# First attention of a fused transformer step: GpSimd adds the returned mixture rows by pairs of tiles, and VectorE takes projected rows ahead of the row sums

## The diff under test

Two things change. The additions of the returned rows move from VectorE to GpSimd, two tiles in one instruction (128x512 elements), ahead of the shift in the slots 3, 4, 7, 8, 11, 12, 15 and 16; the counts in the waits of SyncE and TensorE follow. On VectorE the projected rows of n-3 move from the end of slot n to between the maxima of n and the row sums of n-1.

```diff
-            RETURNED_FROM = 2
+            RETURNED_AT = {4 * (i // 2) + 3 + i % 2: i for i in range(NT // 4)}
 # sync_program
-                            sp.wait_ge(added1, 4 + 2 * max(0, 4 * b + 2 * w - 2))
+                            sp.wait_ge(added1, 4 + 2 * max(0, 2 * b + w - 1))
 # gpsimd_program
+                def add_rows(i):
+                    a_ = acc[:, NT // 2 + 2 * i:NT // 2 + 2 * i + 2, :]
+                    pool.wait_ge(got1_in[i % 2], (2 * K1 + 1 + i // 2) * 16)
+                    pool.tensor_tensor(a_, a_, got[:, i % 2, :, 0, :], ALU.add).then_inc(added1, 1)
+                    pool.wait_ge(added1, 4 + 2 * i + 1)
+                    pool.tensor_tensor(a_, a_, got[:, i % 2, :, 1, :], ALU.add).then_inc(added1, 1)
+
                 def slot(n, items):
                     b, t = n // TPB, n % TPB
+                    if n in RETURNED_AT:
+                        add_rows(RETURNED_AT[n])
                     if t in (1, 2) and b + 1 < NB:
                         keys_apart(pool, b + 1, t - 1)
 # tensor_program
-                            pe.wait_ge(added1, b + 1 if b < 4 else 4 + 2 * (b - 3) * TPB)
+                            pe.wait_ge(added1, 4 + 2 * (b - 3) * K1)
 # vector_program
-                def add_rows(j):
-                    w, t = j // 2 % 2, j % 2
-                    a_ = acc[:, 4 * TPB + j, :]
-                    dve.wait_ge(got1_in[w], (2 * K1 + 1 + j // 4) * 16)
-                    dve.tensor_tensor(a_, a_, got[:, w, t, 0, :], ALU.add).then_inc(added1, 1)
-                    dve.wait_ge(added1, 4 + 2 * j + 1)
-                    dve.tensor_tensor(a_, a_, got[:, w, t, 1, :], ALU.add).then_inc(added1, 1)
-
-                    if 0 <= n - RETURNED_FROM < NT // 2:
-                        add_rows(n - RETURNED_FROM)
                     if live(n):
                         if n == 0:
                             dve.wait_ge(bias1_in, 32)
                         add_bias(n)
                         maxima(n)
+                    if live(n - 3):
+                        projected(n - 3)
                     if live(n - 1):
                         row_sums(n - 1)
                     for k in items:
                         item(k)
-                    if live(n - 3):
-                        projected(n - 3)
```

## The program it belongs to

```python
x = x + attn(moe1(x))            # attn: 64 sequences of 64 tokens, 16 heads of 16, relative bias, softmax
x = x + moe2(cond_attn(x))       # second attention, then 64 experts, 8 for each token

# in moe1: two routed experts for each token, and a shared one
y_sel = y_all[topk_idx, arange(T)[:, None], :]
y = (y_sel * topk_w[..., None]).sum(1)      # the two returned rows of a token
y = y + shared(x)
# in attn
attn = softmax(einsum('bhqd,bhkd->bhqk', q, k) / sqrt(dk) + bias)
out  = einsum('bhqk,bhkd->bhqd', attn, v) @ Wo.T
```

## Where the time went without the edit

| what | value |
|---|---|
| median time | 1669.7 us |
| the profiled execution: its own time, its span | 1671.76 us, 1670.0 us |
| whole span, busy: PE, DVE, ACT, POOL | 84%, 68%, 46%, 59% |
| 282 to 540 us (first attention), busy: PE, DVE, ACT, POOL | 209.9, 202.2, 109.0, 147.5 of 258 us |
| the same: granted TensorE clock, DMA share | 0.93, 0.73 |
| 312 to 408 us in three stretches of 32 us: DVE busy | 30.6, 29.9, 30.3 us |
| 408 to 504 us in three stretches of 32 us: DVE busy | 24.3, 21.9, 26.4 us |
| L1261 (projected rows added), first 14 starts | 311.8 to 413.8 us |
| L1261, next 13 starts | 421.1 to 518.5 us |
| DVE in 310 to 410 us: wait for TensorE ahead of the bias (L1233) | 3.2 us, 5 times |
| DVE in 425 to 525 us: the same wait | 18.6 us, 12 times |
| mean of one: bias L1233, maxima L1240, row sums L1252, reciprocal L1254 | 1219, 1220, 1209, 253 ns |
| mean of one: projected rows L1261, L1263, L1265 | 390, 428, 182 ns |
| mean of one on POOL: shift L1029, normalize L1035; keys L243 | 1900, 1901; 1997 ns |
| one set of four copies of item 7 (L1227) | 1.67 us |

### One profiled run, no edit

One profiled execution on the slowest core, in us unless ns is written; L12 is line 12 of the kernel. 1 busy time (PEld: TensorE's weight loads), 2 busy tenths in 40 slices (PEclk: granted clock), 3 DMA queues, 4 the chain that ended last, 5 costly groups with the idle time before them and its releaser, 6 DMA issues. The chain is left out here.

```text
span 1670.0 us, 35271 instructions
## 1 busy us (share of the span) xinstructions
PE 1395.2 (84%) x11924; PEld 1121.1 (67%) x11925; DVE 1139.9 (68%) x2697; ACT 760.5 (46%) x1346; POOL 982.0 (59%) x922
## 2 busy tenths in 40 slices
PE   6978995778887799999999999872099999889891
PEld 3768982555554477777777777652099988888891
DVE  6665783898775546879787787985045456667775
ACT  3333541444452355756667565552045544444450
POOL 4577775665653111365564746577357777767774
PEclk9989997998999899999999999996599999999996
DMA  9987562599972000021111212166766689998975
GB/s 279 286 255 230 179 205 78 165 263 264 267 208 72 27 1 1 21 84 47 57 68 43 81 49 71 55 224 252 182 194 197 204 266 294 284 286 285 294 230 189
DMA packets 193523, 281.23 MB, mean 168 GB/s; under 512 B 28515, under 2 KB 160240, under 8 KB 190582
## 3 DMA queue, kind: packets, MB, share of 16 engines
q1 hardware_dynamic: 145446, 155.12, 33.9%
q0 software_dynamic: 34560, 84.30, 14.2%
q10 hardware_dynamic: 13392, 40.11, 6.8%
HBM read 137.66 MB, written 152.25 MB: 174 GB/s over the span
## 5 line engine op out<-in xcount | busy, mean ns | idle before, releaser
L2392 POOL DMA_INDIRECT y_rows<-se_ys,se_yidx x320 | 324.4, 1014 | 135.8 <-issue 101.8
L1554 POOL DMA_INDIRECT x_slots<-wide,a_sidx x256 | 257.8, 1007 | 76.3 <-issue 70.8
L1541 POOL TENSOR_TENSOR flat<-flat,a_rs 128x512 f32<-128x512 f32 x64 | 70.0, 1093 | 239.9 <-DVE a_rs L2036 239.5
L2452 PE MATMUL ps<-w_up,se_xsT 128*128 x1280 | 161.4, 281 | 2.2 <-issue 1.1
L2433 PE MATMUL ps<-ident,se_xs 128*128 128x128 f32 x640 | 86.5, 280 | 88.4 <-DMA se_xs<-x_slots 87.3
L2452 PEld LDWEIGHTS ps<-w_up,se_xsT 128*128 128x128 f32 x1280 | 153.7, 197 | 4.7 <-issue 4.3
L2421 PE MATMUL ps<-wide,se_hT 128*128 x640 | 151.5, 380 | 0.8 <-ACT se_hT L2472 0.8
L2433 PEld LDWEIGHTS ps<-ident,se_xs 128*128 128x128 f32 x640 | 75.9, 145 | 101.2 <-issue 93.5
L2421 PEld LDWEIGHTS ps<-wide,se_hT 128*128 128x128 f32 x640 | 115.5, 190 | 13.4 <-issue 1.0
L1624 PE MATMUL ps<-w_up,flat 128*128 128x256 f32 x512 | 117.4, 382 | 4.4 <-ACT flat L1803 4.4
L1029 POOL TENSOR_TENSOR flat<-flat,a_mx 128x1024 f32<-128x1024 f32 x32 | 60.8, 1901 | 99.2 <-DVE a_mx L1240 99.2
(11 more groups left out here) (371 smaller groups left out, 3552.3 us busy)
## 6 DMA issues: line engine op xcount, KB each, us to landing
x_slots<-wide SPq DMA_DIRECT2D x50, 1032.0 KB, 14.5
se_xs<-x_slots SPq DMA_DIRECT2D x80, 516.0 KB
se_got<-y_rows ACTq DMA_DIRECT2D x56, 512.0 KB
wide<-x_slots SPq DMA_DIRECT2D x20, 516.0 KB
e_xr<-in_x SPq DMA_DIRECT2D x16, 512.0 KB, 6.4
w_up<-in_up SPq DMA_DIRECT2D x8, 1024.0 KB, 19.3
wide<-in_down SPq DMA_DIRECT2D x5, 1024.0 KB, 10.4
y_rows<-se_ys,se_yidx POOLq DMA_INDIRECT x320
```

What stands on the lines that cost most here:

```text
L1541: pool.tensor_tensor(pn[:, m % 2].rearrange("p j h k -> p h j k"), sc[:, m % 2, :, :, 0:S], rs[:, m % 2].rearrange("p (h j) -> p h j", h=2 ...
L1554: pool.indirect_dma_start(out=x_slots, out_offset=bass.IndirectOffsetOnAxis(ap=sidx[:, r % 2, t, k_:k_ + 1], axis=0), in_=stage[:, t, k_, ...
L2392: pool.indirect_dma_start(out=y_rows, out_offset=bass.IndirectOffsetOnAxis(ap=yidx[:, (w - 2) % TR, b:b + 1], axis=0), in_=ys[:, (w - 2) % ...
L2452: last = pe.matmul(z_bank[:, b * P:(b + 1) * P], xsT[:, (w - 1) % 2, b, c, :], w_up[:, bass.ds(e[b], 1), c, :].rearrange("p o m -> p (o m) ...
```

## Timing with the edit

The edit cost 1.7% of the run time.

The changed kernel takes 1702.0 us (median of 8 runs, 1697.3 to 1710.4), beside 1673.9 us for the kernel before (8 runs, 1669.6 to 1683.6). The ratio is 1.0168, 95% interval 1.0140 to 1.0197: 28 us slower, where 5 us were forecast.

The account below looks back on a forecast made before the run. VectorE was taken to bound the first attention in tiles 2 to 17, then TensorE and VectorE in turns. First half gains 2 us, blocks 4 to 6 lose 6, the end 2: +6, cut to +5, 1675 us, range 1662 to 1683.

Parts of the forecast that it names:

- The direction: Whole kernel: slower by over 0.3% was given a chance of 0.44, with VectorE waiting 1.5 us for a same-slot projection.
- The t = 3 slots: Slots with t = 3: VectorE waits 1.5 us for the projection, so a slot takes 8.1 us instead of 7.5.
- The t = 0 slots: Slots with t = 0: the copy TensorE's next item needs comes about 1.5 us later, 9.4 us instead of 7.9.
- The last block and the drain: End of the stage: row sums and items come later there too, losing some 2 us more.
- The first half: Blocks with returned rows: 31.4 us with additions against about 30.8 without, gaining about 0.5 us a block, 2 us.
- The blocks 4 to 6: Blocks without additions: each goes from 28.7 to about 30.8 us, losing 2.1 us each, 6 us.
- GpSimd's additions: On GpSimd: some 2.2 us for each pair of tiles, in slots where it waits for maxima; nothing counted on the path.
- The way to the other side: TensorE runs ahead, VectorE never waits for the projection: first half gains 11 us, 1659 us; faster by over 0.3%: 0.24.

## Review

### Why the direction was right and the size wrong

A slot handles one of the 32 tiles, and t is its place in a block of four. VectorE copies item 1 of the next block's queries, keys and values out of PSUM in a slot with t = 0, item 7 in one with t = 3.

**The main cause.** The kernel became 28 us slower (ratio 1.0168, 1.0140 to 1.0197) because VectorE takes the projected rows of tile n-3 ahead of the row sums and ahead of its copies out of PSUM, TensorE waits for those copies, and runs at the lower clock behind the waits. Between 300 and 540 us TensorE waited 17.1 us for item 1, where it had waited 7.7, and 13.8 us for item 7, for which it had not waited. With this reordering alone, and the returned rows left on VectorE, the kernel took 1706.1 us (1.0222); with the returned rows on GpSimd alone 1664.3 us (0.9973). Putting the projected rows back behind the copies in only those slots that have such copies gave 1666.8 us (0.9955).

**The direction: right, by a mechanism that holds, though it had a chance of only 0.44.** The prediction said that the projection a slot needs is made in that same slot, after maxima are over, so that VectorE would wait. In the changed kernel it waits 15.4 us, 11 times, between 310 and 410 us. With the projected rows between row sums and copies, so that the sums fill this time, the kernel took 1676.0 us (1.0021) and the t = 3 slots 6.9 us instead of 8.3: some 25 of the 28 us were gone. That run takes the row sums earlier too, so what the idle wait alone was worth isn't shown.

**The t = 3 slots, forecast at 8.1 us where they took 7.5: right.** Four of the six took 8.30 or 8.31 us (the other two hold more work of VectorE), and three took 7.51 or 7.52 with only the returned rows moved. They cost little: with the new order kept in the slots t = 1, 2 and 3, and undone at t = 0 and in the last block, the kernel took 1670.8 us (0.9990).

**The t = 0 slots, forecast at 9.4 us where they took 7.9: the failed step.** They took 9.85 to 12.7 us, 11.9 on average. The chain of waits was sized well: with five extra, unused matmuls in each of TensorE's two waits five of the seven took 8.95 to 9.03 us, at a granted clock of 1.00. VectorE's copy, forecast 1.5 us later, came 1.1 us later in one of these and 2.0 in one without the extra matmuls. The sum has no term for the other part: TensorE's clock falls behind its waits. In five of the seven slots TensorE waits twice for 2.4 us and more, in the other two 3.4 and 3.9 us ahead of the second item; the granted clock is 0.64 to 0.83, and four matmuls of that item take up to 3.78 us where they took 1.99, while VectorE waits for the scores behind them. The clock makes 17 us of the 26 us lost in the seven t = 0 slots of the trace; the same extra matmuls bring the whole kernel to 1687.3 us (1.0106). The profile before had the warning, in a t = 0 slot that took 9.5 us instead of 7.9 (L213 are four matmuls of the second item; start, duration, in brackets the wait before them and its releaser, the copy of item 1):

```profile
442.49 3.49 PE L213 MATMUL ps<-wide 128*128 128x512 f32 x4 [1.90 <-DVE wide L1219]
```

**The last block and the drain, forecast to lose some 2 us: failed too.** They lost 18.8 us in the trace: 4.8 in the slot of n = 28, one of the seven t = 0 slots, and 14.0 from slot 29 on, 58.7 us instead of 44.7. There the items are those of the second attention, and VectorE copies several of them; TensorE waited 4.3 us for one such copy, and the next eight matmuls took 3.78 us for each four (timeline of the changed kernel):

```profile
541.48 3.78 PE L1995 MATMUL ps<-w_up 128*128 128x512 f32 x4 [4.32 <-DVE a_v L2012]
545.94 3.78 PE L1995 MATMUL ps<-w_up 128*128 128x512 f32 x4 [0.69 <-ACT w_up L2004]
```

With the projected rows at the end of these slots, slot 29 and those behind it took 44.4 us. The 2 us rested on no row of these slots.

**The first half, forecast to gain 2 us: failed, with the other sign.** From slot 4 to slot 16 it lost 5.9 us. The slots t = 1 and 2 gained 6.7 us there as VectorE was freed, as the prediction's 6.6 us a slot has it (6.58 to 6.69 measured); the t = 3 slots lost 2.7, most of it in the one of n = 11, and the t = 0 slots 9.9. With the extra matmuls these lost 6.5, so here the clock is the smaller part and the waits the larger. The blocks 4 to 6, forecast to lose 6 us, lost 11.4.

**GpSimd's additions, counted as free: right.** A pair of tiles took 2.7 us on average, not 2.2, and even so the slots hardly grew: with the additions alone the t = 0 and t = 3 slots took 57.0 and 51.2 us, before 57.2 and 50.6. The 32.6 us taken off VectorE bought about 4 us of the total, since VectorE then waited for TensorE (22.5 us between 316 and 410 us).

**The way to the other side.** It needed TensorE to run so far ahead that VectorE never waits for the projection. It didn't come about: VectorE waited 36.8 us for the projection between 300 and 540 us, 25 times. TensorE was released, for it waited 3.7 us for the projected rows where it had waited 24.8, but it can't run ahead past the copy of item 7, since the first item of the next slot waits for it: it waits 2.43 us there at the head of a t = 0 slot.

What stays open is how the 28 us split exactly between waiting and clock: 10 us of clock by the ratios, 17 by the trace, and in the last tiles nothing is known, since the extra matmuls stood there behind the wait of 4.3 us and not in it (57.5 us with them, 58.7 without). Open is also what the wait of TensorE in slot 2 is, 5.4 us before the change and 8.3 after.

### What to carry to other kernels

When work is moved forward on an engine, look at what it waits for at its new place and at everything that it now stands in front of: a copy that frees a buffer or feeds the next matmul is delayed by the wait and by the work. Where TensorE does much of a stage's work, as here (209.9 of 258 us before the change), look in the same trace for a stretch where it already waits for such a copy, and price the matmuls behind a new wait from there. Not every wait costs this: with the new order in the slots t = 1, 2 and 3 alone TensorE waited 13.7 us in six waits at the heads of the t = 0 slots, and the kernel took 1670.8 us (0.9990). Take the end of a pipeline, where the items differ, as a stage of its own in the sum.

### What the runs showed of the hardware

Adding matmuls that nobody reads made a kernel faster: ten of them in a slot cut that of n = 20 from 12.70 to 9.00 us, with a granted clock of 1.00 instead of 0.65, and the sum of seven such slots from 83.2 to 66.0 us.

VectorE's additions with both inputs in SBUF were stretched beside GpSimd's. In the kernel before, timeline of 292 to 303 us:

```profile
292.24 0.93 DVE L1246 TENSOR_TENSOR acc<-acc,w_up 128x256 f32<-128x256 f32 x1
292.85 2.08 POOL L1035 TENSOR_TENSOR flat<-flat,a_rs 128x1024 f32<-128x1024 f32 x1
293.20 2.01 DVE L1248 TENSOR_TENSOR acc<-acc,w_up 128x256 f32<-128x256 f32 x1
294.89 2.08 POOL L243 TENSOR_TENSOR wide<-wide,own 128x1024 f32<-128x1024 f32 x1
```

L1248 takes 2.01 us here and 0.42 at its shortest; it ends 0.3 us after L1035. The Trainium skill, "SBUF — State Buffer", in "SBUF: two separate sides", says that VectorE and GpSimd share one pair of ports as an exclusive lock, held for a whole instruction, when VectorE reads two inputs from SBUF and GpSimd reads SBUF too. The trace agrees: the bias addition, with one input in PSUM, stays at 1.21 to 1.23 us whatever GpSimd does. Of the 32.6 us that the returned rows took on VectorE (17.6 and 15.0 for 16 each), some 13 would be 32 x 0.41; the rest fits such waiting, which is shown here for one instruction.
